# A decoder layer on one core: projecting the context's keys and values between the last units of the self attention

## The chip, the cores and the metric

One Trainium2 chip, of which the kernel uses one core. The metric is the device time of one launch in microseconds (us). The engines are TensorE (PE; its weight loads are listed as PEld), VectorE (DVE), ScalarE (ACT), GpSimd (POOL) and SyncE (SP), which here only issues transfers.

## What is computed

Eight independent sequences of 512 tokens with 512 features pass through one decoder layer in fp32:

```
x = layernorm(x + self_attention(x))                 # 16 heads of 32, rotary q and k, causal, output bias
x = layernorm(x + cross_attention(ctx, x))           # keys and values from a context of 120 tokens, biases on q, k, v and out
x = layernorm(x + mlp(x) + experts(x))               # gated MLP of 2048; product keys pick 8 of 8192 experts per head, 4 heads
```

In the cross attention `kh = ctx @ Wk.T + bk` and `vh = ctx @ Wv.T + bv`. They depend on the context alone, so nothing in the layer has to come before them.

## The kernel before

The kernel walks over the eight sequences ("batches" in the code) one by one: the first is written out, the other seven are a hardware loop. Each engine has its own program (`batch` under `@block.sync`, `@block.tensor` and so on); the order in each is written by hand, and the engines meet at semaphores. A wait stands in an engine's program, so everything behind it on that engine waits too.

**TensorE's order in a batch.** Projections of q and k for the first head group, v, then 16 units of self attention, `u = 0..15`: four head groups `g` of four token tiles `i`. In unit `u` TensorE does: `turn(u-1, 0)` (transposes of the probabilities of two heads), `self_scores(u)`, `turn(u-1, 1)`, `beside_self(u)` (work that is put there to fill the time in which VectorE and ScalarE make the softmax of unit `u`), `self_values(u-1)`. In the first unit of a later group `spread_sums` (transposes that turn the inverted row sums) and the values come ahead of `beside_self`. `beside_self` holds half of a q or k projection for a later head group in units 0 to 9, nothing in 10 and 11, and in 12 and 14 the first three of the four steps (chunks) of the self attention's output projection for token tile 0. After unit 15 come its two turns, `project_k2`, `spread_sums(3)`, the last values, the rest of the output projection, and then, in turn, transposes of the normed tiles (`turn_norm`) and the cross attention's query projection in three column parts; `project_v2` stands between the first and the second part. Then four units of cross attention, its output projection, the router's projection, and 16 steps of the MLP.

**The other engines.** VectorE takes the maxima of the scores (`self_max`), makes the rotary parts (`rope_parts`, `rope_sum`), inverts the row sums (`invert_sums`), divides, and makes the layer norms (`residual_norms`); between these it does steps of the expert sum of the batch before (`beside`, numbers of steps in `BESIDE_SELF` and its neighbours). ScalarE makes the exponentials (`self_exp`), copies the turned probabilities out of PSUM (`take_turned`), the spread sums (`take_spread`), the transposed norms, and, before the change, the projected keys. POOL issues the gathers of expert rows, which run beside nearly everything.

**The weight ring.** All weights stream through a ring of six 512 KB slots (`RING = 6`); piece `k` of the order lies in slot `k % 6`. `W_Q = (0, 4)` and so on name the two pieces of a matrix; `PIECE_AT` says where a piece lies in DRAM. SP's program (lines 311 to 372) waits for the last reader of a slot and then issues the load that overwrites it. SP also issues the swaps of rotary pairs (`swap`, two transfers each), in the same program. Of the keys' two pieces 10 and 11, the first (`W_K2[0]`, slot 4) is issued once the seventh q/k projection is done with `W_Q[1]`; the second (`W_K2[1]`, slot 5) waits for the last q/k projection, which is in unit 9, and stands behind `swap(b, 7)`, which waits for VectorE's `rope_parts(7)`:

```
sp.wait_ge(proj_done, at(b, 12, 11))
load(W_K2[0])
swap(b, 7)
sp.wait_ge(proj_done, at(b, 12, 12))
load(W_K2[1])
```

Lines that the steps below touch: 403 (projections by feature: q, k, the context's keys, the cross queries), 411 (projections by token: v, the context's values, output projections), 457 (self scores), 501 (turns), 516 (self values), 547 (spread sums), 566 (norm transposes), 289 (ring loads), 737 (ScalarE copies), 795 (self exponentials), 1014 (application of a norm), 1243 (evacuation of the context's values).

Of the kernel before, what the change touches and what calls it, by code (L numbers as in the profile page):

```python
# [27 lines left out]
TT = N // P  # L28
CC = D // P
H = 16  # L30
HD = D // H
LKV = 120
# [7 lines left out]
SELF_UNITS = CC * TT  # L40
UNITS = SELF_UNITS + CC
SPREADS = 2 * CC
# [10 lines left out]

PIECE = 1024
RING = 6
W_Q, W_K, W_V, W_O, W_Q2, W_K2, W_V2, W_O2, W_FQ = (0, 4), (1, 5), (2, 3), (6, 7), (8, 9), (10, 11), (12, 13), (14, 15), (16, 17)
W_MLP = 18
PIECES = W_MLP + 3 * (CHUNKS // 2)
PIECE_AT = (0, 2, 4, 5, 1, 3, 6, 7, 10, 11, 8, 9, 12, 13, 14, 15, 16, 17) + tuple(range(W_MLP, PIECES))
assert PIECES % RING == 0 and sorted(PIECE_AT) == list(range(PIECES))  # L60
LAPS = PIECES // RING

# [86 lines left out]
def at(b, per_batch, k):  # L149

    return b * per_batch + k
# [7 lines left out]
def decoder_layer(nc, x_tok, x_feat, ctx_feat, pieces, keys, table, rows, cols, consts, out, NB=B):  # L159
    with ExitStack() as ctx:  # L160
# [124 lines left out]
        @block.sync  # L285
        def _(sp):
            def load(k):

                sp.dma_start(ring[:, k % RING, :], pieces[PIECE_AT[k]]).then_inc(w_in[k % RING], 16)

            def swap(b, i):

                sp.wait_ge(sined_ready, at(b, 2 * CC, i + 1))
                for odd in range(2):
                    sp.dma_start(swapped[1 - odd:P:2, i % 2, :], sined[odd:P:2, i % 2, :]).then_inc(swap_in[i % 2], 16)


            sp.dma_start(xT[:, :, :], x_feat[0]).then_inc(xT_in, 16)
            load(0)
            for dst, src in ((identf[:, :], consts[:, 0:128]), (rotate[:, :], consts[:, 128:256]),  # L300
                             (cos[:, :], consts[:, 256:768]), (sin[:, :], consts[:, 768:1280]),
                             (vp[:, 0:128], consts[:, 1280:1408]), (vp[:, 128:128 + LKV], consts[:, 1408:1408 + LKV]),
                             (iota8[:, :], consts[:, 1536:1544]),
                             (keysT[:, :, :, :].rearrange("p a m k -> p (a m k)"), keys),
                             (bo_all[:, :], rows[0:1, :].to_broadcast([P, D])),
                             (bo2_all[:, :], rows[1:2, :].to_broadcast([P, D])),
                             (bv2_all[:, :], rows[2:3, :].to_broadcast([P, D])),
                             (bcols[:, 0, :], cols[:, 0:CC]), (bcols[:, 1, :], cols[:, CC:2 * CC])):
                sp.dma_start(dst, src).then_inc(const_in, 16)

            def batch(b):

                if earlier(b):
                    sp.wait_ge(oproj_done, at(b, 2 * TT, 0))
                    sp.dma_start(xT[:, :, :], x_feat[b]).then_inc(xT_in, 16)
                    sp.wait_ge(y_ready, at(b, 2 * TT, 0))
                sp.dma_start(xres[:, :, :], x_tok[b]).then_inc(x_in, 16)
                if earlier(b):
                    sp.wait_ge(v2_done, at(b, 1, 0))
                sp.dma_start(ctxT[:, :, :], ctx_feat[b]).then_inc(ctx_in, 16)  # L320

                for k in range(RING):
                    if earlier(b) and k % 3 < 2:
                        sp.wait_ge(gu_done, at(b, CHUNKS, 2 * (k // 3) - 2))
                    if earlier(b) and k % 3 == 2:
                        sp.wait_ge(down_done, at(b, CHUNKS, 2 * (k // 3) - 2))
                    if earlier(b) or k > 0:
                        load(k)

                swap(b, 0)  # L330
                swap(b, 1)
                sp.wait_ge(proj_done, at(b, 12, 6))
                load(W_Q2[0])
                load(W_Q2[1])
                sp.wait_ge(proj_done, at(b, 12, 7))
                load(W_O[0])
                swap(b, 2)
                sp.wait_ge(proj_done, at(b, 12, 8))
                load(W_O[1])
                for i in range(3, 7):  # L340
                    swap(b, i)
# [3 lines that stand above are left out]
                sp.wait_ge(proj_done, at(b, 12, 12))  # L345
                load(W_K2[1])

                sp.wait_ge(oproj_done, at(b, 2 * TT, TT))
                load(W_V2[0])
                load(W_V2[1])  # L350
                sp.wait_ge(k2_done, at(b, 1, 1))
                load(W_FQ[0])
                load(W_FQ[1])
                sp.wait_ge(v2_done, at(b, 1, 1))
                load(W_MLP)
                load(W_MLP + 1)
                for h in range(2):
                    sp.wait_ge(q2_done, at(b, CC, 2 * h + 2))
                    load(W_O2[h])
                sp.wait_ge(oproj_done, at(b, 2 * TT, 2 * TT))  # L360
                load(W_MLP + 2)
                load(W_MLP + 3)
                for h in range(2):
                    sp.wait_ge(qf_done, at(b, CC, 2 * h + 2))
                    load(W_MLP + 4 + h)

                for g in range(2, CHUNKS // 2):
                    sp.wait_ge(gu_done, at(b, CHUNKS, 2 * g - 2))
                    load(W_MLP + 3 * g)
                    load(W_MLP + 3 * g + 1)  # L370
                    sp.wait_ge(down_done, at(b, CHUNKS, 2 * g - 2))
                    load(W_MLP + 3 * g + 2)

            batch(0)
            with sp.Fori(1, NB) as b:
                batch(b)
            for t in range(TT):
                sp.wait_ge(out_done[t], 16 * NB)
# [3 lines left out]
        def _(pe):  # L382
# [150 lines left out]
            def spread_sums(b, n):  # L533


                pe.wait_ge(rinv_ready, at(b, SPREADS, n + 1))
                if n < CC - 1:
                    pe.wait_ge(sined_ready, at(b, 2 * CC, min(2 * n + 5, 2 * CC)))
                if n == CC - 1:
                    pe.wait_ge(pt_ready, at(b, TURNS, turned_before(SELF_UNITS)))  # L540
                if n == CC:
# [8 lines left out]
            def project_out(b, n, chunks=range(CC)):  # L550

                t = n % TT
                if n == 0 and chunks[0] == 0:
                    pe.wait_ge(spread_ready, at(b, SPREADS, CC - 1))
                pe.wait_ge(attn_ready, at(b, SPREADS, CC * (n // TT) + chunks[-1] + 1))
                last = by_token(b, out_bank(n), W_O if n < TT else W_O2, attn_self if n < TT else attn_cross,
                                slice(t * P, (t + 1) * P), chunks)
# [8 lines left out]
                    last = nc.tensor.transpose(out_bank(n)[:, c * P:(c + 1) * P], src[:, c * P:(c + 1) * P], identf[:, :])  # L566
                last.then_inc(xt_done, 1)

            def project_k2(b):
                pe.wait_ge(ctx_in, at(b, 16, 16))  # L570
                pe.wait_ge(p_ready, at(b, 2 * UNITS, 2 * SELF_UNITS))
                for j in range(CC):
                    last = by_feature(b, accs[0][:, j * LKV:(j + 1) * LKV], W_K2, j, ctxT)
                last.then_inc(k2_done, 1)

            def project_v2(b):
                pe.wait_ge(k2_ready, at(b, 1, 1))
                by_token(b, accs[0][0:LKV, :], W_V2, ctxT, slice(None)).then_inc(v2_done, 1)

            def project_q2(b, j, columns=slice(None)):  # L580

# [48 lines left out]
            def beside_self(b, u):  # L630


                g, i = divmod(u, TT)
                if g < CC - 2 or (g == CC - 2 and i < 2):
                    project_qk(b, 2 * g + 3 + i // 2, range(2) if i % 2 == 0 else range(2, CC))
                if g == CC - 1 and i in (0, 2):
                    project_out(b, 0, range(2) if i == 0 else range(2, 3))

            def batch(b):
                project_qk(b, 0)  # L640
# [19 lines left out]
                            self_values(b, u - 1)  # L660
                for half in range(2):
                    turn(b, SELF_UNITS - 1, half)
                project_k2(b)
                spread_sums(b, CC - 1)
                self_values(b, SELF_UNITS - 1)
                project_out(b, 1, range(3))
# [7 lines left out]
                pe.wait_ge(xt_ready, at(b, 2 * TT, 2))  # L674
                for j in range(2):
                    project_q2(b, j, COLUMNS[0])
                project_v2(b)
                for part in (1, 2):
                    turn_norm(b, part + 1)
                    pe.wait_ge(xt_ready, at(b, 2 * TT, part + 2))  # L680
# [54 lines left out]
        def _(act):  # L735
# [90 lines left out]
            def batch(b, first):  # L826
# [22 lines left out]
                    beside(FIRST_SELF + u)  # L849
                for half in range(2):  # L850
                    take_turned(b, SELF_UNITS - 1, half)
                act.wait_ge(k2_done, at(b, 1, 1))
                for j in range(CC):
                    last = copy(k2T[:, j, :], accs[0][:, j * LKV:(j + 1) * LKV], bias=bcols[:, 1, j:j + 1])
                last.then_inc(k2_ready, 1)
                beside(FIRST_OUT)
                take_spread(b, CC - 1)
                beside(FIRST_OUT + 1)
# [64 lines left out]
        def _(dve):  # L923
# [59 lines left out]
            def divide(b, n):  # L983
# [3 lines left out]
                dve.wait_ge(spread_ready, at(b, SPREADS, n + 1))  # L987
                v.tensor_tensor((attn_self if n < CC else attn_cross)[:, n % CC, :], O[:, :], rinvs[:, :],
                                ALU.mult).then_inc(attn_ready, 1)

            def norm_stats(src, slot):
                link(v.bn_stats(out=stats[:, :], in_=src))
# [207 lines left out]
            def batch(b, first):  # L1200
# [17 lines left out]
                for u in range(SELF_UNITS):  # L1218
# [12 lines left out]
                        rope_sum(b, 2 * g + 3)  # L1231
                    if i == 3 and g < CC - 2:
                        rope_parts(b, 2 * g + 4)
                invert_sums(b, CC - 1)
                beside(FIRST_OUT)
                divide(b, CC - 1)
# [2 lines left out]
                beside(FIRST_OUT + 2)  # L1239
                residual_norms(b, (2,))  # L1240
                residual_norms(b, (3,))
                dve.wait_ge(v2_done, at(b, 1, 1))
                v.tensor_tensor(v2[0:LKV, :], accs[0][0:LKV, :], bv2_all[0:LKV, :], ALU.add).then_inc(v2_ready, 1)
                beside(FIRST_OUT + 3)
                for u in range(SELF_UNITS, UNITS):
                    i = u - SELF_UNITS
# [189 lines left out]
```

## Time and profile before

| what | us |
|---|---|
| median of 3 runs | 3384.15 (3383.05 to 3394.92) |
| the profiled execution: its own time | 3385.38 |
| its span, first to last instruction | 3383.7 |
| busy: PE, PEld | 2976.3, 1571.2 |
| busy: DVE, ACT, POOL | 2531.0, 1481.8, 1341.1 |

The rows further down are of this one execution. Times in a timeline are us from the start of the span; a merged row gives start, duration, engine, line, operation, names, shape, count, and in brackets the idle time before it with what ended it. A fp32 matmul is recorded as two instructions. The stretch shown, from about 1270 to 1440 us, is the fourth batch (the loop's third), from the middle of its self attention to the start of its MLP.

### The profile page before, as it was taken

How to read it: one execution, taken by the hardware profiler on the slowest of the kernel's cores; microseconds unless marked ns; L12 is line 12 of the kernel's file. 1: busy time of each engine (PE TensorE's matmuls, PEld its weight loads, DVE VectorE, ACT ScalarE, POOL GpSimd, SP SyncE). 2: the span in 40 equal slices, each digit the busy share in tenths (PEclk: the TensorE clock that was granted, in tenths of full speed). 3: DMA queues.
4: the chain of work that ended last, by engine and by line, in shares of the span. 5: the costliest groups of instructions: out<-in, count | busy, mean ns of one | idle time of the engine just before them, and what ended most of it. 6: DMA issues, size and time to landing. Idle time of an engine off the chain costs nothing.

```text
span 3383.7 us, 48121 instructions
## 1 busy us (share of the span) xinstructions
PE 2976.3 (88%) x14384; PEld 1571.2 (46%) x14384; DVE 2531.0 (75%) x5587; ACT 1481.8 (44%) x4630; POOL 1341.1 (40%) x1077
## 2 busy tenths in 40 slices
PE   8889988998989989899988999899988998989944
PEld 4554345543555445543455434554355543554411
DVE  3448777897778867788778878788777886878843
ACT  4534355343643435534454435533364333543421
POOL 1017622365215641166321763226621464215742
PEclk9989999999989999899998999999998999989976
DMA  4219965489546894379753896548944689437953
GB/s 148 77 61 353 345 215 162 175 307 369 174 130 258 311 335 160 101 296 352 247 181 108 352 348 225 164 156 310 371 166 145 247 312 339 163 100 294 321 186 143
DMA packets 222712, 779.16 MB, mean 230 GB/s; under 512 B 25680, under 2 KB 27088, under 8 KB 220368
## 3 DMA queue, kind: packets, MB, share of 16 engines
q0 software_dynamic: 158464, 562.11, 46.6%
q1 hardware_dynamic: 63952, 213.55, 17.2%
q8 instruction: 132, 2.16, 0.2%
q14 instruction: 164, 1.34, 0.1%
HBM read 733.61 MB, written 8.39 MB: 219 GB/s over the span
## 4 chain that ended last, share of the span: by engine, by line
PE 32%; DVE 28%; issue 14%; DMA 12%; ACT 8%; POOL 4%; SPq 0%; DVEq 0%; POOLq 0%; ACTq 0%
DMA rowsG<-table_dram,idx 10%; DVE y L1129 9%; PE S L411 5%; PE T L501 5%; ACT vp L804 5%; POOL rowsG L1332 4%; PE M L403 4%; DVE rowsG L1088 4%; PE T L403 3%; PE S L457 3%; ACT vp L795 2%; DVE top1i L1042 2%; DMA swapped<-sined 2%; PE O L516 2%; PE S L626 2%
## 5 line engine op out<-in xcount | busy, mean ns | idle before, releaser
L1332 POOL DMA_INDIRECT rowsG<-table_dram,idx x1024 | 1286.1, 1256 | 1343.7 <-DVE y L1129 736.4
L1129 DVE SCALAR_TENSOR_TENSOR y<-rowsG,gall,y 128x512 f32<-128x512 f32 x944 | 708.6, 751 | 22.5
L746 ACT ACTIVATE rowsG<-rowsG 128x512 f32<-128x512 f32 x688 | 424.2, 617 | 646.4 <-DVE rowsG L1088 646.3
L1088 DVE TENSOR_TENSOR rowsG<-rowsG,x 128x2048 f32<-128x2048 f32 x172 | 394.8, 2296 | 259.4 <-DMA rowsG<-table_dram,idx 221.2
L626 PE MATMUL S<-ring,qT 128*128 128x512 f32 x1024 | 481.9, 615 | 89.4 <-DVE qT L1198 89.3
L615 PE MATMUL T<-actT,ring 128*128 128x512 f32 x1024 | 450.7, 593 | 0.0
L501 PE MATMUL T<-identf,vp 128*128 128x128 f32 (+1 forms) x1792 | 289.8, 302 | 92.1 <-ACT vp L804 56.4
L626 PEld LDWEIGHTS S<-ring,qT 128*128 128x128 f32 x1024 | 195.9, 196 | 364.1 <-issue 239.8
L737 ACT ACTIVATE pT<-T 128x512 f32<-128x512 f32 (+3 forms) x512 | 264.2, 558 | 203.4 <-PE T L501 203.1
L615 PEld LDWEIGHTS T<-actT,ring 128*128 128x128 f32 x1024 | 193.9, 190 | 242.1 <-issue 241.1
L501 PEld LDWEIGHTS T<-identf,vp 128*128 128x128 f32 (+1 forms) x1792 | 218.9, 153 | 169.4 <-issue 135.1
L965 DVE TENSOR_REDUCE nmax<-S 128x2 f32<-128x1024 f32 (+3 forms) x256 | 199.1, 819 | 120.3 <-PE S L460 118.6
L795 ACT ACTIVATE vp<-S,nmax 128x256 f32<-128x256 f32 (+3 forms) x512 | 263.2, 536 | 38.0 <-DVE nmax L965 38.0
L615 PE MATMUL M<-actT,ring 128*128 128x512 f32 x512 | 230.2, 592 | 0.0
L615 PE MATMUL O<-actT,ring 128*128 128x512 f32 x512 | 230.2, 592 | 0.0
L1096 DVE CUSTOM_DVE_ANT_0 rowsG<-rowsG,x 128x512 f32<-128x512 f32 x336 | 217.0, 687 | 1.2 <-DVE gall L1105 1.2
L1339 POOL DMA_DIRECT2D out_dram<-y x32 | 18.5, 579 | 419.0 <-DVE y L1014 415.9
L804 ACT ACTIVATE vp<-S,nmax 128x120 f32<-128x120 f32 x512 | 176.0, 405 | 15.2 <-DVE nmax L971 15.2
L411 PE MATMUL S<-ring,xT 128*128 128x512 f32 x384 | 177.7, 617 | 0.0
L403 PE MATMUL M<-xT,ring 128*128 128x512 f32 x320 | 155.0, 608 | 5.6 <-issue 5.6
L403 PE MATMUL T<-actT,ring 128*128 128x128 f32 (+1 forms) x768 | 125.0, 316 | 34.2 <-ACT actT L737 27.9
L615 PEld LDWEIGHTS O<-actT,ring 128*128 128x128 f32 x512 | 97.3, 190 | 122.5 <-issue 122.5
(151 smaller groups left out, 3803.0 us busy)
## 6 DMA issues: line engine op xcount, KB each, us to landing
ring<-pieces_dram SPq DMA_DIRECT2D x336, 512.0 KB, 6.5
xres<-bo_all POOLq DMA_DIRECT2D x16, 1024.0 KB, 10.9
swapped<-sined SPq DMA_DIRECT2D x128, 128.0 KB, 2.7
rowsG<-table_dram,idx POOLq DMA_INDIRECT x1024, 7.1
xT<-x_feat_dram SPq DMA_DIRECT2D x8, 1024.0 KB, 9.5
xres<-x_tok_dram SPq DMA_DIRECT2D x8, 1024.0 KB, 12.8
out_dram<-y POOLq DMA_DIRECT2D x32, 256.0 KB, 2.5
ctxT<-ctx_feat_dram SPq DMA_DIRECT2D x8, 240.0 KB, 14.0
```

The source lines that it names most:

```text
L403: last = mm(dst[:, columns], lhsT=w[:, c, (j % 2) * P:(j % 2 + 1) * P], rhs=rhs[:, c, columns], start=(c == 0), stop=(c == CC - 1))
L411: last = mm(dst.rearrange("p (s f) -> p s f", s=2), lhsT=lhs[:, c, columns], rhs=w[:, c], start=(c == 0), stop=(c == CC - 1))
L501: last = nc.tensor.transpose(T[0:size, bank, dst:dst + P], prob[:, hh, k * size:(k + 1) * size], identf[:, :])
L615: last = mm(gu_banks[k % 2][side], lhsT=w[:, c, (k % 2) * P:(k % 2 + 1) * P], rhs=actT[:, c, :], start=(c == 0), stop=(c == CC - 1))
L626: last = mm(accs[t], lhsT=hid[k % 2][:, t * P:(t + 1) * P], rhs=w, start=(k == 0), stop=(k == CHUNKS - 1))
L737: return nc.scalar.activation(dst, src, ACT.Identity, bias=bias, scale=scale)
L746: last = nc.scalar.activation(row, row, ACT.Identity, accum_out=dots[:, t, h * TOPK + e:h * TOPK + e + 1])
L795: last = nc.scalar.activation(prob[:, hh, 0:width], S[:, hh, 0:width], ACT.Exp, bias=nmax[:, u % 2, hh:hh + 1], accum_out=rsum[:, g % 2, t ...
L804: last = nc.scalar.activation(prob[:, hh, t * LKV:(t + 1) * LKV], S[:, hh, t * LKV:(t + 1) * LKV], ACT.Exp, bias=nmax[:, u % 2, hh * TT + ...
L1088: v.tensor_tensor(rows_, rows_, bc(x2[:, t, :], 1, [P, HALF, D]), ALU.mult).then_inc(prod_ready, 1)
L1129: ins = v.scalar_tensor_tensor(out=y3[:, t, :], in0=rowsG[:, g % SLOTS, D:EROW], scalar=gall[:, t, column:column + 1], in1=base, op0=ALU.m ...
L1332: g.indirect_dma_start(out=rowsG[:, n % SLOTS, :], out_offset=None, in_=table, in_offset=bass.IndirectOffsetOnAxis(ap=idx[:, t, e:e + 1], ...
```

## The change

The keys' projection is cut into two halves (features 0 to 255 and 256 to 511) that go into `beside_self` of units 10 and 11; the values' projection is cut by chunks and goes into units 13 and 14; the three chunks of the output projection for tile 0 that stood in units 12 and 14 go into unit 15. Both projections write PSUM bank `M` in place of `S`. The keys are evacuated by VectorE (four `tensor_scalar`) after unit 11's steps, in place of four ScalarE copies after unit 15; the values' evacuation stays on VectorE and moves to unit 14. The ring's order is changed to fit: the values' weights take the early slots of the cross queries', these are loaded once the values are projected, the output weights after the self attention's output projection, the first MLP pieces after the cross attention's.

```diff
-W_Q, W_K, W_V, W_O, W_Q2, W_K2, W_V2, W_O2, W_FQ = (0, 4), (1, 5), (2, 3), (6, 7), (8, 9), (10, 11), (12, 13), (14, 15), (16, 17)
+W_Q, W_K, W_V, W_O, W_V2, W_K2, W_O2, W_Q2, W_FQ = (0, 4), (1, 5), (2, 3), (6, 7), (8, 9), (10, 11), (12, 13), (14, 15), (16, 17)
...
                 sp.wait_ge(proj_done, at(b, 12, 6))
-                load(W_Q2[0])
-                load(W_Q2[1])
+                load(W_V2[0])
+                load(W_V2[1])
...
-                sp.wait_ge(oproj_done, at(b, 2 * TT, TT))
-                load(W_V2[0])
-                load(W_V2[1])
                 sp.wait_ge(k2_done, at(b, 1, 1))
                 load(W_FQ[0])
                 load(W_FQ[1])
                 sp.wait_ge(v2_done, at(b, 1, 1))
+                load(W_Q2[0])
+                load(W_Q2[1])
+                sp.wait_ge(oproj_done, at(b, 2 * TT, TT))
+                load(W_O2[0])
+                load(W_O2[1])
+                for h in range(2):
+                    sp.wait_ge(q2_done, at(b, CC, 2 * h + 2))
+                    load(W_MLP + 2 + h)
+                sp.wait_ge(oproj_done, at(b, 2 * TT, 2 * TT))
                 load(W_MLP)
                 load(W_MLP + 1)
-                for h in range(2):
-                    sp.wait_ge(q2_done, at(b, CC, 2 * h + 2))
-                    load(W_O2[h])
-                sp.wait_ge(oproj_done, at(b, 2 * TT, 2 * TT))
-                load(W_MLP + 2)
-                load(W_MLP + 3)
...
-                if n < CC - 1:
-                    pe.wait_ge(sined_ready, at(b, 2 * CC, min(2 * n + 5, 2 * CC)))
+                if n < CC - 2:
+                    pe.wait_ge(sined_ready, at(b, 2 * CC, 2 * n + 5))
+                if n == CC - 2:
+                    pe.wait_ge(k2_ready, at(b, 1, 1))
...
                 if n == 0 and chunks[0] == 0:
-                    pe.wait_ge(spread_ready, at(b, SPREADS, CC - 1))
+                    pe.wait_ge(v2_ready, at(b, 1, 1))
...
+            def project_k2(b, js):
+                if js[0] == 0:
+                    pe.wait_ge(ctx_in, at(b, 16, 16))
+                    pe.wait_ge(sined_ready, at(b, 2 * CC, 2 * CC))
+                for j in js:
+                    last = by_feature(b, M[:, j * LKV:(j + 1) * LKV], W_K2, j, ctxT)
+                if js[-1] == CC - 1:
+                    last.then_inc(k2_done, 1)
+
+            def project_v2(b, chunks):
+                if chunks[0] == 0:
+                    pe.wait_ge(spread_ready, at(b, SPREADS, CC - 1))
+                last = by_token(b, M[0:LKV, :], W_V2, ctxT, slice(None), chunks)
+                if chunks[-1] == CC - 1:
+                    last.then_inc(v2_done, 1)
...
-                if g == CC - 1 and i in (0, 2):
-                    project_out(b, 0, range(2) if i == 0 else range(2, 3))
+                elif g == CC - 2:
+                    project_k2(b, range(2) if i == 2 else range(2, CC))
+                elif i in (1, 2):
+                    project_v2(b, range(2) if i == 1 else range(2, CC))
+                elif i == 3:
+                    project_out(b, 0, range(3))
...
-                project_k2(b)
                 spread_sums(b, CC - 1)
...
-                project_v2(b)
                 for part in (1, 2):
...
-                act.wait_ge(k2_done, at(b, 1, 1))
-                for j in range(CC):
-                    last = copy(k2T[:, j, :], accs[0][:, j * LKV:(j + 1) * LKV], bias=bcols[:, 1, j:j + 1])
-                last.then_inc(k2_ready, 1)
...
+            def take_k2(b):
+                dve.wait_ge(k2_done, at(b, 1, 1))
+                for j in range(CC):
+                    last = v.tensor_scalar(k2T[:, j, :], M[:, j * LKV:(j + 1) * LKV], bcols[:, 1, j:j + 1], None, ALU.add)
+                last.then_inc(k2_ready, 1)
...
+                    if i == 3 and g == CC - 2:
+                        take_k2(b)
+                    if i == 2 and g == CC - 1:
+                        take_v2(b)
...
-                dve.wait_ge(v2_done, at(b, 1, 1))
-                v.tensor_tensor(v2[0:LKV, :], accs[0][0:LKV, :], bv2_all[0:LKV, :], ALU.add).then_inc(v2_ready, 1)
```

(`take_v2` holds the last two lines with `M` in place of `accs[0]`; `PIECE_AT` follows the new order.)

## Rows read from the trace of the kernel before

**Rows 1.** The page, busy time of TensorE.

```profile
PE 2976.3 (88%) x14384; PEld 1571.2 (46%) x14384; DVE 2531.0 (75%) x5587; ACT 1481.8 (44%) x4630; POOL 1341.1 (40%) x1077
```

**Rows 2.** Timeline of TensorE, units 5 to 8 of the fourth batch.

```profile
1272.95 0.93 PE L457 MATMUL S<-kT,qT 32*128 32x384 f32 x8
...
1278.56 0.71 PE L457 MATMUL S<-kT,qT 32*128 32x256 f32 x8
...
1283.29 0.50 PE L457 MATMUL S<-kT,qT 32*128 32x128 f32 x8
...
1284.40 1.88 PE L403 MATMUL M<-xT,ring 128*128 128x512 f32 x4
...
1287.16 1.14 PE L457 MATMUL S<-kT,qT 32*128 32x512 f32 x8
```

**Rows 3.** The same timeline, unit 10 to the keys' projection.

```profile
1298.66 0.71 PE L457 MATMUL S<-kT,qT 32*128 32x256 f32 x8
...
1306.42 1.14 PE L457 MATMUL S<-kT,qT 32*128 32x512 f32 x8 [0.43 <-DVE kT L959]
...
1312.21 0.93 PE L457 MATMUL S<-kT,qT 32*128 32x384 f32 x8
...
1317.33 0.71 PE L457 MATMUL S<-kT,qT 32*128 32x256 f32 x8 [0.18 <-ACT vp L795]
...
1321.50 0.50 PE L457 MATMUL S<-kT,qT 32*128 32x128 f32 x8 [0.18 <-ACT vp L795]
...
1324.86 0.44 PE L501 MATMUL T<-identf,vp 128*128 128x128 f32 x2 [0.19 <-ACT vp L795]
1325.13 3.73 PE L403 MATMUL S<-ctxT,ring 128*128 128x120 f32 x32
1328.70 0.60 PE L547 MATMUL T<-identf,rinvs 128*128 128x128 f32 x4
```

**Rows 4.** The same timeline, the values' projection to the first MLP step.

```profile
1346.20 3.60 PE L411 MATMUL S<-ring,ctxT 128*120 128x512 f32 x8
1349.63 0.60 PE L566 MATMUL S<-identf,xres 128*128 128x128 f32 x4
...
1352.81 0.60 PE L566 MATMUL S<-identf,xres 128*128 128x128 f32 x4
...
1404.85 11.43 PE L411 MATMUL S<-ring,xT 128*128 128x512 f32 x26
...
1439.30 7.13 PE L615 MATMUL T<-actT,ring 128*128 128x512 f32 x16
```

**Rows 5.** Timeline of ScalarE: unit 12's last exponential, unit 15's last copy.

```profile
1311.19 0.70 ACT L795 ACTIVATE vp<-S,nmax 128x512 f32<-128x512 f32 x1
...
1325.33 0.38 ACT L737 ACTIVATE pT<-T 128x256 f32<-128x256 f32 x1 [0.16 <-PE T L501]
```

**Rows 6.** Timeline of VectorE, the fourth tile's norm and the values' evacuation.

```profile
1348.48 0.55 DVE L1014 TENSOR_SCALAR xres<-xres,mv,rstd 128x512 f32<-128x512 f32 x1
1349.83 0.69 DVE L1243 TENSOR_TENSOR v<-S,bv_all 120x512 f32<-120x512 f32 x1 [0.81 <-PE S L411]
```

**Rows 7.** Timeline of SP's queue, the load of `W_K2[1]`.

```profile
1300.48 0.52 SPq L289 DMA_DIRECT2D ring<-pieces_dram  x1
```

**Rows 8.** Transfers, 1289 to 1299 us: the load of `W_K2[0]`; last number: us to landing.

```profile
ring<-pieces_dram SPq DMA_DIRECT2D x1, 512.0 KB, 7.5
```

**Rows 9.** Transfers, 1306.7 to 1312 us, all queues: packets, MB, share.

```profile
q0 software_dynamic: 204, 0.70, 38.1%
```

**Rows 10.** Transfers, 82 to 90 us: the load of `W_K2[0]` in the first batch.

```profile
ring<-pieces_dram SPq DMA_DIRECT2D x1, 512.0 KB, 4.0
```

**Rows 11.** Timeline of TensorE: a matmul group in the MLP behind an idle time.

```profile
1083.88 5.40 PE L626 MATMUL S<-ring,qT 128*128 128x512 f32 x8 [2.45 <-DVE qT L1198]
```

**Rows 12.** Stretches: busy us by engine, then granted clock, DMA share, GB/s.

```profile
1084.10:1087.40 3.30, 3.30 (x5) 1.24 (x5) 3.27 (x4) 0.42 (x1) 2.69 (x3) 0.50 0.97 365
...
1486.00:1490.00 4.00, 1.82 (x5) 0.87 (x5) 3.74 (x6) 2.54 (x8) 3.09 (x4) 1.00 1.01 406
```

More of the change, by code:

```diff
@@ L55 @@
 RING = 6
-W_Q, W_K, W_V, W_O, W_Q2, W_K2, W_V2, W_O2, W_FQ = (0, 4), (1, 5), (2, 3), (6, 7), (8, 9), (10, 11), (12, 13), (14, 15), (16, 17)
+W_Q, W_K, W_V, W_O, W_V2, W_K2, W_O2, W_Q2, W_FQ = (0, 4), (1, 5), (2, 3), (6, 7), (8, 9), (10, 11), (12, 13), (14, 15), (16, 17)
 W_MLP = 18
 PIECES = W_MLP + 3 * (CHUNKS // 2)
-PIECE_AT = (0, 2, 4, 5, 1, 3, 6, 7, 10, 11, 8, 9, 12, 13, 14, 15, 16, 17) + tuple(range(W_MLP, PIECES))
+PIECE_AT = (0, 2, 4, 5, 1, 3, 6, 7, 12, 13, 8, 9, 14, 15, 10, 11, 16, 17) + tuple(range(W_MLP, PIECES))
 assert PIECES % RING == 0 and sorted(PIECE_AT) == list(range(PIECES))
@@ L567, in turn_norm @@
                 last.then_inc(xt_done, 1)
-            def project_k2(b):
-                pe.wait_ge(ctx_in, at(b, 16, 16))
-                pe.wait_ge(p_ready, at(b, 2 * UNITS, 2 * SELF_UNITS))
-                for j in range(CC):
[L573 to L578, printed above, removed]
+            def project_k2(b, js):
[12 more added lines that the diff above has]
+                    last.then_inc(v2_done, 1)
             def project_q2(b, j, columns=slice(None)):
@@ L851, in batch @@
                     take_turned(b, SELF_UNITS - 1, half)
-                act.wait_ge(k2_done, at(b, 1, 1))
-                for j in range(CC):
-                    last = copy(k2T[:, j, :], accs[0][:, j * LKV:(j + 1) * LKV], bias=bcols[:, 1, j:j + 1])
-                last.then_inc(k2_ready, 1)
                 beside(FIRST_OUT)
@@ L989, in divide, with take_v2 @@
                                 ALU.mult).then_inc(attn_ready, 1)
+            def take_k2(b):
[3 more added lines that the diff above has]
+                last.then_inc(k2_ready, 1)
+            def take_v2(b):
+                dve.wait_ge(v2_done, at(b, 1, 1))
+                v.tensor_tensor(v2[0:LKV, :], M[0:LKV, :], bv2_all[0:LKV, :], ALU.add).then_inc(v2_ready, 1)
             def norm_stats(src, slot):
```

## The prediction

> **What bounds the kernel now.** I read the page first: TensorE is busy for 88% of the span [rows 1], so a moved piece of TensorE work pays only where it lands in time in which TensorE now waits. Then the timeline of TensorE through one batch, unit by unit, to find that time. In units 5 to 7 `beside_self` holds half a q or k projection and the rows follow one another without a bracket [rows 2]. From unit 10 on brackets appear: the scores of units 12, 14 and 15 and the last turn stand behind waits for VectorE or ScalarE [rows 3], since there is too little beside work. The keys' projection then takes 1328.70 - 1325.13 = 3.57 us, and the values' 1349.63 - 1346.20 = 3.43 us, back to back with their neighbours [rows 3, 4]. Both are the price of 7.0 us a batch that the change tries to hide. Last I read the transfers, since the projections now come 20 us and more earlier than before and their weights may not be there [rows 7 to 10].
>
> **Units 10 and 11.** They get the two halves of the keys' projection, 3.73 / 2 = 1.87 us each [rows 3], as long as the half projection of 1.88 us in unit 7 [rows 2]. So the pattern is units 6 and 7: from scores to scores two units later 1287.16 - 1278.56 = 8.60 us [rows 2]. Before, units 10 and 11 take 1306.42 - 1298.66 = 7.76 us [rows 3]. Cost +0.84 us.
>
> **Unit 12** loses its two chunks of the output projection. What then sets unit 13's scores is ScalarE's exponentials: the last of unit 12 ends at 1311.19 + 0.70 = 1311.89 [rows 5] against the scores at 1312.21 [rows 3]. Between nothing and these 0.32 us can be gained; I take half, -0.15 us.
>
> **Unit 13** gets half of the values' projection, 3.60 / 2 = 1.80 us [rows 4], against 1.88 us in the pattern. Pattern 1278.56 - 1272.95 = 5.61 us [rows 2], before 1317.33 - 1312.21 = 5.12 us [rows 3]: +0.49 - 0.08 = +0.41 us. **Unit 14**, the other half: pattern 1283.29 - 1278.56 = 4.73 us [rows 2], before 1321.50 - 1317.33 = 4.17 us [rows 3], its one removed chunk included: +0.48 us.
>
> **Unit 15 and the end of the self attention.** Before, from unit 15's scores to the last spread sums 1328.70 - 1321.50 = 7.20 us [rows 3], with the keys' projection inside. After, unit 15 has three chunks; four cost 3.60 us [rows 4], so three 2.70, which is 0.82 us over the half projection of the pattern. There the next unit's place is reached after 1287.16 - 1283.29 = 3.87 us [rows 2], so the last turn starts at 4.69 us. The keys' projection was also a cover: behind it ScalarE copied the last turn's result. Without it the spread sums wait for that copy, which ends 1325.33 + 0.38 - 1324.86 = 0.85 us after the turn's start [rows 3, 5]: 5.55 us and a semaphore, 5.6. So -1.6 us. The sum of units 10 to 15 is 0.84 - 0.15 + 0.41 + 0.48 - 1.6 = -0.02 us: by themselves the moves inside the self attention give nothing, because they only exchange one wait for another.
>
> **The values' place between the query parts** is the gain: -3.43 us [rows 4]. Its cover was the norms of tiles 2 and 3 on VectorE. The transpose of tile 3 stood 1352.81 - 1349.63 = 3.18 us behind that of tile 2 [rows 4], so it would now be wanted at 1346.20 + 3.18 = 1349.38; that tile's norm ends at 1348.48 + 0.55 = 1349.03 [rows 6]. It fits by 0.35 us; tile 2's norm is ahead of it in VectorE's program. Together -3.45 us a batch, if no weight is late.
>
> **The late weight.** TensorE will want the second half of the keys' weights in unit 11, where unit 7 began its projection: 1284.40 - 1278.56 = 5.84 us after the scores one unit before [rows 2], that is at 1298.66 + 5.84 = 1304.50. The load is issued at 1300.48 [rows 7]; it can't come sooner, as it stands in SP's program behind the last swap, and the change leaves that there. Bounds of the landing: 4.0 us after issue, as the same matrix's first half in the first batch, where no expert rows are gathered [rows 10], and 7.5 us, as that half in this batch [rows 8]. The first gives 1304.5 and no wait, the second 1308.0 and 3.5 us. The trace decides between them: from 1306.7 on only the software queue, the gathers, moves anything [rows 9], so the load's data are through by then; with a few tenths for its completion I take 1306.9, a wait of 2.4 us. Queued behind it on TensorE are the rest of unit 11 and all after; VectorE waits for the keys to evacuate, and `invert_sums(2)` and unit 12's maxima stand behind that, but these need TensorE's next scores anyway. I take 2.4 us in each of the seven loop batches and nothing in the first [rows 10].
>
> The Trainium skill, DMA: Bandwidth & Descriptors, section "Anatomy of one DMA", gives 2.0 us and the bytes over 436 GB/s for a transfer (fitted there on the GpSimd path), an estimate of 3.2 us here. By it there would be no wait; the 7.5 us of rows 8 speaks against it in this stretch.
>
> **The clock.** A wait of 2.4 us on TensorE can cost more than itself. Behind an idle time of 2.45 us in the MLP eight matmuls took 5.40 us [rows 11] in place of 3.60 us [rows 4], and the granted clock stood at 0.50, the lower level of 1.2 GHz [rows 12]. In another stretch of 4.00 us with 1.82 us busy, so 2.18 us idle, it stayed at 1.00 [rows 12]. Mine lies between, nearer to the first, and the rows don't tell whether it is long enough, so I charge 1.80 us in half of the seven: +6.3 us. [...]
>
> **What I cost at nothing.** The keys' evacuation by VectorE: not in the trace; from below zero, or four times 0.69 us, the values' evacuation of four times the columns [rows 6], above. I take 1 us, nearer to the short end as each has 120 columns. Its user, the spread sums of group 2, comes behind unit 12's scores: by the pattern these start 1287.16 - 1284.40 - 1.87 = 0.89 us after the second half's end and take 1.14 [rows 2], so 2.0 us of cover. At the upper bound, 2.8 us, 0.8 us would show. ScalarE's four copies fall away, but ScalarE was waiting there. The values' evacuation, 0.69 us [rows 6], is wanted by the output projection in unit 15, behind a unit's values, turn and scores; if VectorE's steps hold it up, those 0.69 us show at most. The ring: the values' weights come in the queries' old place, long before unit 13. The queries' weights are issued at the values' end, ahead of unit 15's scores; between these and their use lie the 5.6 us to the spread sums and three tiles of output projection of 3.60 us [rows 4], over 16 us; a landing of 7.5 us fits. The first MLP pieces are issued at the end of the cross output projection, 1404.85 + 11.43 = 1416.28, and wanted at 1439.30 [rows 4]. The output weights are issued ahead of the cross attention, far earlier than needed. No swap moves in SP's program, and POOL's second bias transfer still waits for the same transpose, only sooner.
>
> **Sum.** Eight batches at -3.45 give -27.6; seven waits of 2.4 give +16.8; the clock +6.3: -4.5 us. From the profiled execution's 3385.38 that is 3380.9; it stands 1.2 us above the median of the runs shown, so 3379.7 on that scale. A measurement of this kernel tells about 0.5%, 17 us, from no change, so this counts as none.
>
> **Rivals.**
> - *No wait.* The second half lands as in the first batch. For it: rows 10; against: rows 8 and 9, with the gathers beside the load. -27.6 us, 3356.6. Chance 0.15. The skill's figure above would make this case come true.
> - *The wait eats all and more.* The place is unit 11, the mechanism the load of `W_K2[1]` among the gathers. It turns to a loss where the wait passes 3.45 us, that is a landing of 1304.50 + 3.45 - 1300.48 = 7.5 us after issue, just that of rows 8. With that landing and the lower clock behind every wait a batch stands at -3.45 + 3.5 + 1.8 = +1.85; seven of these less 3.45 are +9.5 us, 3393.7. At 9 us it would be +20, 3404. Against: rows 9. Chance 0.12, of which half is beyond 0.5%.
> - *The values were a cover after all.* Tile 3's norm is later than 0.35 us. Each us of it costs 8 us; with 1 us late 3388, still no change. Chance 0.05.
> - *The forecast*, a wait of about 2.4 us, chance 0.68; its own range goes from 3373, no lower clock at all, to 3386, lower clock behind each wait.
>
> **The range.** Downward it reaches to a wait of 1.2 us without the clock, 3373.4 - 8.4 = 3365, and a little into the first rival, 3362; upward into the second, 3392. Faster by over 0.5%: the first rival and a little of the forecast's lower side, 0.18. Slower by over 0.5%: half of the second and a little more, 0.08. Within: 0.74.
>
> **What would show it.** In the changed kernel's timeline: a bracket of about 2.4 us with a DMA as releaser ahead of the second half of the keys' projection in unit 11, in seven batches and not in the first; the scores of unit 12 about 3.2 us later after unit 10's than before; units 13 and 14 without their brackets; the query parts standing 3.4 us closer together; in some batches the lower clock behind the bracket. Wrong would be: no such bracket, a bracket at tile 3's norm transpose, or time won in the cross attention, of which I expect no change.

## The result, and the profile after

The changed kernel is slower: 3399.95 us median (3393.46 to 3412.97), beside 3384.15 for the kernel before in the same series; the ratio is 1.0044, 95% interval 1.0032 to 1.0057. In a second series on another occasion it was 1.0024 (1.0012 to 1.0036). By the two ratios it costs 15 and 8 us, where about 4.5 us less was forecast, a change too small to measure. The profiled execution after took 3395.76 us with a span of 3394.1, 10.4 us more than the span before.

TensorE's timeline of the fourth batch, from unit 10's scores on; the rows answer to [rows 3].

```profile
1298.41 0.71 PE L457 MATMUL S<-kT,qT 32*128 32x256 f32 x8
...
1299.95 1.94 PE L403 MATMUL M<-ctxT,ring 128*128 128x120 f32 x16
...
1307.01 2.04 PE L403 MATMUL M<-ctxT,ring 128*128 128x120 f32 x16 [2.53 <-DMA ring<-pieces_dram]
...
1309.92 1.14 PE L457 MATMUL S<-kT,qT 32*128 32x512 f32 x8
...
1314.27 1.09 PE L501 MATMUL T<-identf,vp 128*128 128x128 f32 x8 [1.75 <-ACT vp L804]
1315.53 1.20 PE L457 MATMUL S<-kT,qT 32*128 32x384 f32 x8 [0.17 <-ACT vp L804]
...
1317.06 1.91 PE L501 MATMUL T<-identf,vp 128*128 128x128 f32 x8
1318.77 2.23 PE L411 MATMUL M<-ring,ctxT 128*120 128x512 f32 x4
...
1322.75 0.71 PE L457 MATMUL S<-kT,qT 32*128 32x256 f32 x8
...
1327.48 0.50 PE L457 MATMUL S<-kT,qT 32*128 32x128 f32 x8
...
1333.26 0.66 PE L549 MATMUL T<-identf,rinvs 128*128 128x128 f32 x4 [0.76 <-ACT pT L746]
```

New brackets stand in three places. The spread sums wait 0.76 us for the copy of the last turn, as forecast when the keys' cover went. The keys' second half stands behind 2.53 us of waiting for its weights. And unit 12, from which the output projection's chunks were taken, now has 1.75 and 0.17 us of waiting for ScalarE's exponentials (the line is 804 in this kernel); before, two chunks stood there, and the next scores came in the row without a bracket [rows 3]:

```profile
1309.45 1.96 PE L411 MATMUL M<-ring,actT 128*128 128x512 f32 x4 [0.44 <-ACT rinvs L737]
```

Behind the second wait the eight transposes at 1317.06 take 1.91 us where those at 1314.27 took 1.09. The view by stretches (busy us by engine, then the granted clock) shows why:

```profile
1307.00:1312.20 5.20, 5.16 (x56) 3.68 (x60) 2.45 (x7) 0.87 (x3) 0.00 (x0) 1.00 0.71 237
1312.50:1314.30 1.80, 0.05 (x5) 0.04 (x1) 1.80 (x3) 1.80 (x6) 0.00 (x0) 1.00 0.47 184
1316.20:1319.40 3.20, 3.20 (x17) 2.43 (x14) 2.12 (x4) 1.69 (x4) 0.00 (x0) 0.50 0.00 0
```

In this batch the clock outlasted the first wait (1.00 from 1307) and fell to its lower level of 1.2 GHz behind unit 12's. In the second batch it fell behind the wait for the weights, and the keys' second half took twice as long; from 497.5 to 501.2 us the granted clock is 0.50:

```profile
494.35 0.61 PE L501 MATMUL T<-identf,vp 128*128 128x128 f32 x4
497.54 3.77 PE L403 MATMUL M<-ctxT,ring 128*128 128x120 f32 x16 [2.59 <-DMA ring<-pieces_dram]
501.24 1.08 PE L516 MATMUL O<-pT,vp 128*32 128x128 f32 x16
```

TensorE's waits, all batches (total us, times, longest): this wait stands in seven batches, and not in the first. In the fourth batch the load was issued at 1300.83 and landed 6.1 us later.

```profile
PE M L403 <- DMA ring<-pieces_dram: 17.1, 7, 2.8
```

The place that the values left, query parts and norm transposes, answers to [rows 4], where this query part stood ahead of the values:

```profile
1342.67 3.69 PE L403 MATMUL T<-actT,ring 128*128 128x256 f32 x16 [0.78 <-issue]
```

Nothing took the values' place, the first transpose comes at 1350.98 without a bracket and the next 3.17 us behind it:

```profile
1347.43 3.71 PE L403 MATMUL T<-actT,ring 128*128 128x256 f32 x16 [0.93 <-ACT actT L746]
1350.98 0.60 PE L568 MATMUL S<-identf,xres 128*128 128x128 f32 x4
...
1354.15 0.60 PE L568 MATMUL S<-identf,xres 128*128 128x128 f32 x4
```

VectorE's two evacuations, of the keys (four in 1.09 us) and of the values:

```profile
1309.09 1.09 DVE L999 TENSOR_SCALAR k2T<-M,bcols 128x120 f32<-128x120 f32 x4 [2.44 <-PE M L403]
...
1327.39 0.69 DVE L1004 TENSOR_TENSOR v<-M,bv_all 120x512 f32<-120x512 f32 x1
```

Two measures compare the kernels, both worked from the starts of the score groups in TensorE's timelines: the length of units 11 and 13 by batch (from their scores to the next unit's), and the time from unit 10's scores to the first cross scores, over the eight batches. The names are those of the experiments below.

```
us, batch 1 to 8         unit 11                                    unit 13                                    unit 10 to cross, sum
before                   3.46 3.58 3.65 3.60 3.69 3.61 3.60 3.60    5.12 in each                               458.7
after                    3.93 9.19 6.39 6.72 7.91 6.99 6.76 6.43    5.60 5.60 5.60 7.22 5.60 7.22 7.22 7.22    465.9
after, again (e1)        3.93 8.12 8.36 8.09 8.89 8.33 6.57 7.84    5.60 5.60 5.60 7.22 5.60 7.14 7.22 5.60    470.7
load first (e2)          3.93 3.93 4.06 3.95 3.93 3.93 3.93 3.93    6.34 7.18 7.07 6.45 5.60 7.04 7.20 7.14    446.6
slots exchanged (e3)     3.93 in each                               6.60 7.01 7.17 7.22 5.60 6.95 7.22 7.20    446.6
filler (e4)              5.72 6.58 6.62 6.40 7.03 6.67 6.84 6.77    7.16 5.60 7.06 7.03 6.64 6.30 7.03 6.74    467.2
unit 12 filled (e6)      3.93 8.57 6.20 8.65 6.36 6.62 7.05 7.89    5.60 in each                               448.4
slots and unit 12 (e5)   3.93 in each                               5.60 in each                               424.4
keys alone (e8)          3.93 in each                               5.13 in each                               445.5
```

After, the stretch costs 7.3 us more than before. A batch without either loss, put together from the rows of the table and the other units (4.80 + 3.93 + 5.60 + 5.60 + 4.73 + 29.90 = 54.6), would be 2.8 us shorter than before (57.4), and so is the first batch (54.2 against 57.1): -22.6 us in all. The waits give back 17.1. Unit 11 has another 5.8 us beyond 3.93 and the waits (50.4 - 27.5 - 17.1). Of these 0.26 us a batch, 1.8 in all, come with the wait at full clock too (in the fourth batch 6.72 - 3.93 - 2.53, with the clock at 1.00). The lower clock gives back the other 4.0, four times 1.62 in unit 13 (6.5) and 0.4 in unit 12: 10.9 us. Sum -22.6 + 17.1 + 1.8 + 10.9 = +7.2, the 7.3 but for rounding. The other 3 us of the span lie elsewhere: 1.7 between the first cross scores and the router's similarities (632.4 after, 630.7 before), the rest in the stages before and behind, which differ by some 2 us between the two profiles of this kernel.

### The profile page after: what moved, and what is told of

It reads as the page before. It is cut to its first block, busy times and chain, and to the rows that moved or that the text cites. A ratio compares the mean times of both kernels' runs of the same rounds, so it can differ in the third digit from the quotient of the medians.

```text
span 3394.1 us, 48107 instructions
## 1 busy us (share of the span) xinstructions
PE 2985.0 (88%) x14384; PEld 1576.7 (46%) x14384; DVE 2537.0 (75%) x5619; ACT 1473.2 (43%) x4598; POOL 1352.7 (40%) x1077
## 4 chain that ended last, share of the span: by engine, by line
PE 32%; DVE 28%; DMA 14%; issue 14%; ACT 7%; POOL 4%; SPq 1%; DVEq 0%; POOLq 0%; ACTq 0%
DMA rowsG<-table_dram,idx 11%; DVE y L1144 9%; PE S L411 5%; ACT vp L813 5%; PE T L501 5%; PE M L403 4%; POOL rowsG L1349 4%; DVE rowsG L1103 3%; PE T L403 3%; PE S L457 3%; PE O L516 2%; DVE top1i L1057 2%; DMA swapped<-sined 2%; PE S L633 2%; PE M L411 2%
```

## The experiments

Theory A: the loss comes from the late weights and from the lower clock that two idle times bring, the wait in unit 11 and the emptied unit 12. Theory B: it comes from the ring's new order (pieces late elsewhere) or from VectorE's added evacuations.

**The changed kernel again**, unedited, as the base of its series (e1).

> The changed kernel once more, as the base for the runs beside it. Theory A (the late second half of the keys' weights, and the lower clock that it and the emptied unit 12 bring): 3400 us, ratio 1.004; the wait for the ring in unit 11 adds up to 17 us over seven batches, and in about six of eight batches one unit from 11 to 14 takes 1.5 us longer at the lower clock. Theory B (the ring's new order starves later stages, or VectorE's added evacuation delays it): the same time, but a second profile shows waits for the ring or for VectorE elsewhere that the kernel before does not have.

Measured: 3394.91 us, 1.0024 (1.0012 to 1.0036), less than expected. Waits for the ring in unit 11 again, 17.4 us:

```profile
PE M L403 <- DMA ring<-pieces_dram: 17.4, 7, 2.7
```

Unit 11 has 11.3 us beyond 3.93 and the waits (56.2 - 27.5 - 17.4), of which 1.8 come with the waits at full clock too, as above. So the lower clock cost 9.5 us in unit 11, 1.0 in unit 12 and 4.8 in unit 13, 15.3 in all; it moved between the units against the first profile. The fourth and the sixth batch lost time to it in both units 11 and 13. No other wait for the ring is new.

**The slots exchanged (e3):** keys in the early slots, values in the late ones.

```diff
-W_Q, W_K, W_V, W_O, W_V2, W_K2, W_O2, W_Q2, W_FQ = (0, 4), (1, 5), (2, 3), (6, 7), (8, 9), (10, 11), (12, 13), (14, 15), (16, 17)
+W_Q, W_K, W_V, W_O, W_K2, W_V2, W_O2, W_Q2, W_FQ = (0, 4), (1, 5), (2, 3), (6, 7), (8, 9), (10, 11), (12, 13), (14, 15), (16, 17)
...
                 sp.wait_ge(proj_done, at(b, 12, 12))
-                load(W_K2[1])
+                load(W_V2[1])
...
                 sp.wait_ge(k2_done, at(b, 1, 1))
+                load(W_Q2[0])
+                load(W_Q2[1])
+                sp.wait_ge(v2_done, at(b, 1, 1))
                 load(W_FQ[0])
                 load(W_FQ[1])
-                sp.wait_ge(v2_done, at(b, 1, 1))
-                load(W_Q2[0])
-                load(W_Q2[1])
```

> The keys' and the values' weights change places in the ring: the keys' two pieces take the early slots 2 and 3, the values' the slots 4 and 5, so the piece that lands late is wanted only in unit 13. All else as in the changed kernel. Theory A: no wait in unit 11, so 17 us less, and about 4 us less of lower clock: 3379 us, ratio 0.9985, unit 11 takes 3.9 us in every batch. Theory B: the later pieces and the evacuations are as in the changed kernel, so it stays at 3395 or above.

Measured: 3369.57 us, 0.9957 (0.9942 to 0.9973). TensorE's timeline, fourth batch:

```profile
1301.75 1.94 PE L403 MATMUL M<-ctxT,ring 128*128 128x120 f32 x16
...
1308.91 1.09 PE L501 MATMUL T<-identf,vp 128*128 128x128 f32 x8 [1.75 <-ACT vp L804]
1310.18 1.26 PE L457 MATMUL S<-kT,qT 32*128 32x384 f32 x8 [0.18 <-ACT vp L804]
...
1311.77 1.91 PE L501 MATMUL T<-identf,vp 128*128 128x128 f32 x8
1313.47 2.17 PE L411 MATMUL M<-ring,ctxT 128*120 128x512 f32 x4
```

The keys' second half has no bracket, and 0.67% of the time is gone against e1; unit 11 alone gives 28.7 us (60.1 to 31.4 over the eight batches). This edit changes which of two matrices is late and nothing of the evacuations; of the later pieces only the cross queries' (`W_Q2`) and the router's weights (`W_FQ`) change places. So theory B falls as the main cause. But unit 12's idle time now lowers the clock in seven of eight batches, 10.2 us in unit 13, more than in either profile of the changed kernel.

**A filler in the wait (e4).** The wait stays, TensorE is busy in most of it.

```diff
+                else:
+                    for j in range(2):
+                        by_feature(b, M[:, j * LKV:(j + 1) * LKV], W_K2, j, ctxT)
                 for j in js:
```

> The wait for the keys' second half stays, but TensorE repeats the first half's matmuls (1.8 us, same values written again) ahead of it, so most of the wait is spent busy. Theory A with a share of the clock: unit 11 no longer loses more than the wait itself, the two batches with 1.5 to 3 us extra there lose that: 4 us less, 2 us more in the first batch, 3397 us, ratio 1.0035; the lower clock in unit 13 stays where it is due to unit 12. If the clock has no part in unit 11: 3402.

Measured: 3391.53 us, 1.0021 (1.0010 to 1.0032): as e1, and below what was expected, since e1 was too. The wait that was left:

```profile
1308.82 1.94 PE L403 MATMUL M<-ctxT,ring 128*128 128x120 f32 x16
1311.19 2.04 PE L403 MATMUL M<-ctxT,ring 128*128 128x120 f32 x16 [0.42 <-DMA ring<-pieces_dram]
...
1318.45 1.12 PE L501 MATMUL T<-identf,vp 128*128 128x128 f32 x8 [1.74 <-ACT vp L807]
1319.71 1.66 PE L457 MATMUL S<-kT,qT 32*128 32x384 f32 x8
```

Unit 11's extra falls to 1.8 us (46.9 in the seven loop batches, less 27.5, 12.5 of filler and 5.1 of waits), just what comes with the waits at full clock, so the other 9.5 us of it in e1 were the clock's. The part that did not hold is that unit 13 would stay: it now loses 8.8 us, in seven of eight batches. The lower clock was moved, not removed: where the wait no longer brings it, unit 12 does.

**Unit 12 filled (e6),** the late weight left as it is.

```diff
-                elif i in (1, 2):
-                    project_v2(b, range(2) if i == 1 else range(2, CC))
-                elif i == 3:
-                    project_out(b, 0, range(3))
+                elif i < 2:
+                    project_v2(b, range(2) if i == 0 else range(2, CC))
+                else:
+                    project_out(b, 0, range(2) if i == 2 else range(2, 3))
...
-                    if i == 2 and g == CC - 1:
+                    if i == 1 and g == CC - 1:
                         take_v2(b)
```

> The changed kernel with the halves of the values' projection in units 12 and 13 in place of 13 and 14, and the three chunks of the output projection in 14 and 15 (two and one) in place of 15. The late weight stays. Theory A: unit 12 has no idle 1.7 us any more, so unit 13 keeps the full clock in all batches (6.5 us less), and the end of unit 15 is about 1 us a batch shorter (8 us less): 3385 us, ratio 1.0005; the wait in unit 11 is still 17 us. If unit 12's idle time is not what lowers the clock: 3392 and the 7.2 us units stay.

Measured: 3375.40 us, 0.9973 (0.9965 to 0.9982), 10 us better than expected. Fourth batch:

```profile
1309.77 3.16 PE L403 MATMUL M<-ctxT,ring 128*128 128x120 f32 x16 [2.90 <-DMA ring<-pieces_dram]
...
1317.06 1.98 PE L411 MATMUL M<-ring,ctxT 128*120 128x512 f32 x4 [0.22 <-ACT rinvs L746]
1318.88 1.04 PE L501 MATMUL T<-identf,vp 128*128 128x128 f32 x8
1319.85 0.93 PE L457 MATMUL S<-kT,qT 32*128 32x384 f32 x8
```

Unit 12's bracket of 1.75 us is 0.22, unit 13 takes 5.60 us in every batch, and the wait for the weights is untouched (17.5 us in all) and still lowers the clock there. But the edit does a second thing: one chunk of the output projection goes from unit 15 to unit 14, and from unit 15's scores to the cross scores it is 28.4 us in place of 29.9. Of the 22.3 us that the stretch gains on e1, 11.8 are this; unit 13 gives 4.8, and the other 5.7 come from units 11 and 12, where the lower clock fell otherwise behind the same wait. (The execution profiled, 3384.51 us, is the slowest of the twelve.)

**Both mends (e5),** the edits of e3 and e6 together.

> Both mends together: the keys' weights in the early slots, and the values' halves in units 12 and 13. Theory A (two idle times, each of which lowers the clock if the other has not): neither is left, so unit 11 takes 3.9 us and unit 13 5.6 us in all batches, from unit 10's scores to the cross scores 53.0 us against 57.4 us before; 8 times -4.4 us, less some 2 us given back between the cross attention and the router: 3353 us, ratio 0.990. If the moves in themselves cost something beside the two idle times: 3365 or above.

Measured: 3356.93 us, 0.9918 (0.9904 to 0.9932), the fastest version; it beats both kernels. Fourth batch:

```profile
1292.86 1.94 PE L403 MATMUL M<-ctxT,ring 128*128 128x120 f32 x16
...
1298.49 1.98 PE L411 MATMUL M<-ring,ctxT 128*120 128x512 f32 x4 [0.22 <-ACT rinvs L746]
1300.31 1.04 PE L501 MATMUL T<-identf,vp 128*128 128x128 f32 x8
1301.29 0.93 PE L457 MATMUL S<-kT,qT 32*128 32x384 f32 x8
```

No wait for the ring and no lower clock is left in these units. The stretch gives 34.3 us against the kernel before, the median 31. Against e1 it gives 46.3: the waits 17.4 and what comes with them 1.8, the lower clock 15.3, unit 15 11.8. The late MLP pieces and both evacuations are still those of the change, so theory B is not needed for the loss in this stretch.

**The keys alone (e8).** Units 10 and 11 and VectorE's evacuation as in the change, weights in the early slots; values and output projection stay where they were. The queries' weights take the late slots; the ring's order behind them goes back to that of the kernel before, but that the router's and the cross attention's output weights change places (those lines are not shown).

```diff
                 elif g == CC - 2:
                     project_k2(b, range(2) if i == 2 else range(2, CC))
-                elif i in (1, 2):
-                    project_v2(b, range(2) if i == 1 else range(2, CC))
-                elif i == 3:
-                    project_out(b, 0, range(3))
+                elif i in (0, 2):
+                    project_out(b, 0, range(2) if i == 0 else range(2, 3))
...
                     project_q2(b, j, COLUMNS[0])
+                project_v2(b)
```

> The keys alone are moved (units 10 and 11, bank M, evacuated by VectorE, their weights in the early slots); the values stay between the query parts and the output projection's chunks in units 12 and 14. Theory A: units 10 and 11 cost 1.0 us more, the end of unit 15 2.9 us less (7.2 to 4.3), unit 12 is as before, no new idle time and no lower clock: -1.9 us a batch, 3371 us, ratio 0.9955. Rival, by the terms of the forecast (the keys were a cover, moving them gives little) or by VectorE's added evacuation: 3384 or above.

Measured: 3377.45 us, 0.9974 (0.9964 to 0.9985). Less than expected, but a gain: 13.1 us in the stretch. The last turn and the spread sums, whose cover the keys had been, are only 1 us apart:

```profile
1305.58 1.98 PE L411 MATMUL M<-ring,actT 128*128 128x512 f32 x4 [0.22 <-ACT rinvs L742]
...
1321.02 0.44 PE L501 MATMUL T<-identf,vp 128*128 128x128 f32 x2 [0.19 <-ACT vp L800]
1321.94 0.66 PE L549 MATMUL T<-identf,rinvs 128*128 128x128 f32 x4 [0.47 <-ACT pT L742]
```

With it theory B's second half falls too: VectorE evacuates the keys here as in the changed kernel, and the time is shorter than before. Two batches lost 1.5 us at the end of unit 15, to the lower clock once more; in the fifth the spread sums took 1.11 us and the next six matmuls 3.70, and the view by stretches has the clock at 0.50:

```profile
1723.54 1.11 PE L549 MATMUL T<-identf,rinvs 128*128 128x128 f32 x4 [0.47 <-ACT pT L742]
1724.58 0.66 PE L516 MATMUL O<-pT,vp 128*32 128x128 f32 x8
1725.17 3.70 PE L411 MATMUL S<-ring,actT 128*128 128x512 f32 x6
```

```profile
1723.60:1726.80 3.20, 3.20 (x14) 1.69 (x15) 2.51 (x5) 0.60 (x1) 2.29 (x4) 0.50 0.86 233
```

**The load ahead of the swap (e2).** In SP's program `load(W_K2[1])` stands ahead of `swap(b, 7)`.

```diff
-                swap(b, 7)
                 sp.wait_ge(proj_done, at(b, 12, 12))
                 load(W_K2[1])
+                swap(b, 7)
```

> The changed kernel with the keys' second piece issued ahead of the last swap in SP's program in place of behind it. Theory A: it is issued about 3.6 us earlier and lands before TensorE wants it, so the 17 us of waits are gone and the lower clock shows in unit 13 alone, as with the exchanged slots: 3370 us, ratio 0.9957. If the swap that is now behind the load delays the rotary sum that unit 12 needs: a wait for VectorE ahead of unit 12's scores, 3376 us.

Measured: 3380.36 us, 0.9980 (0.9969 to 0.9991). SP's queue and TensorE, fourth batch: the load now goes 2.1 us ahead of the swaps, and the second half has no bracket.

```profile
1294.87 0.33 SPq L289 DMA_DIRECT2D ring<-pieces_dram  x1
1296.99 2.46 SPq L295 DMA_DIRECT2D swapped<-sined  x2
```

```profile
1302.49 1.96 PE L403 MATMUL M<-ctxT,ring 128*128 128x120 f32 x16
```

The place in one queue was enough to make the weights late. In the stretch e2 and e3 are equal (446.6), and no wait for the swap stands ahead of unit 12's scores; that its median gained 8 us where e3's gained 16 is not explained by its profile, whose execution took less than its median.

**The kernel before, first MLP pieces late (e7).** Only the ring's order at the start of the MLP is the change's.

```diff
-                sp.wait_ge(v2_done, at(b, 1, 1))
-                load(W_MLP)
-                load(W_MLP + 1)
...
                 sp.wait_ge(oproj_done, at(b, 2 * TT, 2 * TT))
+                load(W_MLP)
+                load(W_MLP + 1)
                 load(W_MLP + 2)
```

> The kernel before, with only the loads of the first two MLP pieces moved behind the cross attention's output projection, to where the changed kernel has them. Theory A: hidden, 3386 us, ratio 1.000. Theory B (the ring's order starves the start of the MLP): 3392 or above, with waits for the ring at the first MLP step.

Measured: 3386.35 us, 0.9997 (0.9987 to 1.0007): nothing. The first MLP step follows the similarities without a bracket (lines are one lower in this kernel):

```profile
1441.60 2.08 PE L603 MATMUL S<-keysT,kT 64*128 64x128 f32 x32 [0.23 <-ACT vp L736]
1443.61 6.70 PE L614 MATMUL T<-actT,ring 128*128 128x512 f32 x15
```

## Why the prediction was wrong

- **The late weight** was right: 2.4 us in each of seven batches, none in the first, 16.8 us; measured 17.1 and 17.4, and 1.8 more that come with the waits. In the fourth batch the load landed at 1306.9, as forecast (1300.83 + 6.1). e3 and e2 show that the wait comes from the slot and from the place in SP's queue.
- **The values' place** was right: -3.43 us. From the query part ahead of it to the next norm transpose it was 1349.63 - 1342.67 = 6.96 us before and is 1350.98 - 1347.43 = 3.55 us now, 3.41 less. No bracket stands at tile 3's norm, so the rival of the values as a cover fell. The covers named for the ring's order, the evacuations and the queries' weights held (e7, e8, the timelines).
- **Unit 12 is the step that failed.** The forecast saw that ScalarE's exponentials would set unit 13's scores and took -0.15 us for it. That was right: unit 12 takes 5.60 us in place of 5.76. But it did not ask what TensorE does meanwhile, and put this at nothing: TensorE stands idle for 1.9 us, and in most batches this lowers the clock when nothing before has (e3, e4: seven of eight, 0.7 to 1.6 us each in unit 13). It cost 6.5 us in the first profile and 4.8 in the second. e6 took the idle time away and the loss in unit 13 was gone in all eight batches.
- **The clock was mis-sized** with it: 6.3 us, for half of the waits in unit 11, against 10.9 and 15.3 measured over units 11 to 13. What lies behind the late weight, 4.4 and 10.5 us of it, is on both sides of the 6.3; the rest is unit 12's. The row with 2.18 us idle at full clock [rows 12] was read as if the length of the idle time alone decided; 1.75 and 0.17 us in unit 12 were enough.
- **The moves themselves** gave -22.6 us, not -27.6: a batch gained 2.8 in place of 3.45. These 5.0 us, nearly as much as unit 12's clock, come in small terms. The keys' halves took 1.94 us, not 1.87, a values' half 1.88, not 1.80, from unit 15's scores to the spread sums it was 5.78 us, not 5.6, and from the spread sums to the query part ahead of the values' old place 14.17 us (1347.43 - 1333.26) against 13.97 (1342.67 - 1328.70).
- **The rivals.** The loss that the rival of the longer wait gave came about, but not its condition: it asked for a landing 7.5 us after issue and a wait of over 3.45 us, and the waits were 2.2 to 2.8 us. The emptied unit 12 and the smaller gain of the moves supplied the rest.

Terms as measured, in the first profile: -22.6 + 18.9 (17.1 and 1.8) + 10.9 = +7.2 us, where the forecast had -27.6 + 16.8 + 6.3 = -4.5. What stays open: from the first cross scores to the router's similarities every version with the keys moved takes 1.1 to 2.5 us more than the two with the keys in the old place (631.8 to 633.0 against 630.5 and 630.7). The output projection there is slower (its matmuls 636 ns against 617 on the mean, after and before) and the cross attention faster. The slower projection goes with the clock: in the fourth batch its first six matmuls take 4.88 us after and 3.49 before, the 26 at its end 11.43 in both, and over the projection the mean granted clock is 0.88 in six of eight batches after and in two before, 0.92 to 0.97 in the others. No run was made to show what lowers it there.

## What to carry to other kernels

When work is moved to fill a gap, price the place that it left and the place whose earlier filler it pushed out: an idle time made anew on TensorE can cost nothing by itself (unit 12 took 5.60 us against 5.76) and yet bring a lower clock for the unit behind it. A projection moved ahead needs its weights ahead too; look at the slot's last reader and at what stands before the load in the issuing queue, and give the early slot to the matrix that is wanted first. Two idle times that bring the same lower clock hide each other in part: a filler in one (e4) took 9.5 us of lower clock from unit 11, and unit 13 then lost 8.8 us in place of 4.8. The filler took as long as the waiting that it replaced (12.5 us against 12.3) and gave no measured time against e1. The late weight mended by its cause gave 0.7% against e1 (e3), unit 12 filled 0.5% (e6), both 1.1% (e5); about half of e6's gain in the stretch and a quarter of e5's is the chunk that left unit 15, not the clock.

## What was not expected of the hardware

An idle time of 1.75 us and another of 0.17 us on TensorE, between narrow matmuls and transposes, brought the granted clock to 0.50 in the fourth batch of the changed kernel. Four of its eight batches have this loss in unit 13, and seven of eight where no wait for weights comes before (e2, e3). Yet 2.18 us between dense 512-column matmuls left it at 1.00 [rows 12], and so did 1.67 and 0.24 us in unit 12 of the changed kernel's first batch, 5.60 us in unit 13 in both profiles, with no wait in unit 11 before it. What beside the length of the idle time decides was not tried.
